# Graph network on one core: the first layer's table lookup issued ahead of a wait, and 57 rounds of rows gathered early instead of 53

### What does this kernel compute?

```python
h = relu(layernorm(x))
# L0: graph convolution with degree norms
xs = h * (out_deg ** -0.5)[:, None]
agg = zeros_like(h).at[dst].add(xs[src])
x = x + agg * (in_deg ** -0.5)[:, None]
h = relu(layernorm(x))
# L1: encoders, two message-passing steps, decoder; _mlp = silu(x@w0+b0)@w1+b1
n = _ln(_mlp(h, node_enc))
e = _ln(_mlp(edge_attr_8, edge_enc))
for s in range(2):
    ce = concatenate([e, n[src], n[dst]], axis=-1)
    e = e + _ln(_mlp(ce, edge_blk[s]))
    agg = segment_sum(e, dst)
    n = n + _ln(_mlp(concatenate([n, agg]), node_blk[s]))
return x + _mlp(n, dec)
```

### Which lines change?

In `first_layer`, TensorE's `look(n.back(2))` is moved from behind `sums` and `turn` to the place ahead of the wait for the one-hots, and inside `look` the wait is for the masked product of the round before (`of_top_ok`) in place of its sum (`x_ok`). `AHEAD` goes from 53 to 57.

```diff
-AHEAD = 53
+AHEAD = 57
...
                 def look(n):
                     if not n.exists():
                         return
                     wait(pe, hot_ok, n)
-                    wait(pe, x_ok, n.back(1))
+                    wait(pe, of_top_ok, n.back(1))
...
                     turn_in(n)
                     second(n.back(2))
                     encode(n.back(1))
+                    look(n.back(2))
                     wait(pe, oh_ok, n.back(2))
                     sums(n.back(4))
                     turn(n.back(4))
-                    look(n.back(2))
```

### What does the profiler show before the change?

One profiled execution on the slowest core, in us unless ns is written; L12 is line 12 of the kernel. 1 busy time (PEld: TensorE's weight loads), 2 busy tenths in 40 slices (PEclk: granted clock), 3 DMA queues, 4 the chain that ended last, 5 costly groups with the idle time before them and its releaser, 6 DMA issues. The chain is left out here.

```text
span 11178.7 us, 218509 instructions
## 1 busy us (share of the span) xinstructions
PE 8379.5 (75%) x59358; PEld 6693.7 (60%) x59358; DVE 7328.7 (66%) x17464; ACT 5692.5 (51%) x10097; POOL 8200.7 (73%) x8631
## 2 busy tenths in 40 slices
PE   5678888877777788888899999866666666666666
PEld 4567777777777566666666666544444444444444
DVE  9989999888888677777788888633333333333333
ACT  0146666555555466666666666544444444444444
POOL 6767777777775477777777777677777777777776
PEclk9789999988888899999999999888888888888888
DMA  3322222232222344444444444433333333333332
GB/s 75 62 46 53 53 52 54 53 54 53 53 53 52 79 108 108 109 109 109 110 118 118 118 118 118 104 69 69 69 69 69 69 69 72 72 72 71 72 72 58
DMA packets 1434785, 870.02 MB, mean 78 GB/s; under 512 B 972677, under 2 KB 1126294, under 8 KB 1433407
## 3 DMA queue, kind: packets, MB, share of 16 engines
q1 hardware_dynamic: 1016930, 595.89, 19.6%
q0 software_dynamic: 275392, 215.29, 13.0%
q10 hardware_dynamic: 141744, 50.91, 1.9%
HBM read 628.49 MB, written 248.64 MB: 78 GB/s over the span
## 5 line engine op out<-in xcount | busy, mean ns | idle before, releaser
L2512 POOL DMA_INDIRECT edge_blk_g<-sender_part,idx_all x3128 | 2951.4, 944 | 998.4 <-issue 953.0
L2103 POOL DMA_INDIRECT edge_blk_g<-sender_part,idx_all x2741 | 2592.4, 946 | 1026.0 <-issue 834.6
L170 POOL DMA_INDIRECT gather_ring<-sender_x,idx_all x2422 | 2297.0, 948 | 774.0 <-issue 768.8
L2566 PE MATMUL edge_blk_hps<-ident,edge_blk_g 128*128 128x128 f32 x3128 | 619.6, 359 | 1433.2 <-DMA edge_blk_g<-sender_part,idx_all 1433.2
L2566 PEld LDWEIGHTS edge_blk_hps<-ident,edge_blk_g 128*128 128x128 f32 x3128 | 521.9, 252 | 1758.6 <-DMA edge_blk_g<-sender_part,idx_all 1758.2
L2654 DVE SCALAR_TENSOR_TENSOR agg<-edge_blk_aggps,vecs,agg 64x64 f32 x782 | 221.4, 283 | 1700.8 <-PE edge_blk_aggps L2528 1621.2
L1656 PE MATMUL fl_aggps<-fl_ohb,fl_gx 128*96 128x64 f32 x6256 | 664.4, 263 | 622.9 <-DVE fl_ohb L1792 620.0
L2596 ACT ACTIVATE edge_blk_h<-edge_blk_hps,vecs 128x512 f32<-128x512 f32 x391 | 268.6, 687 | 1588.0 <-PE edge_blk_hps L2566 1588.0
L1732 ACT ACT_TABLE_LOAD x782 | 1003.3, 1283 | 113.6 <-PEq L97 99.9
L1656 PEld LDWEIGHTS fl_aggps<-fl_ohb,fl_gx 128*96 128x96 f32 x6256 | 609.7, 176 | 695.6 <-DVE fl_ohb L1792 580.9
L2582 ACT ACT_TABLE_LOAD x782 | 1003.3, 1283 | 30.0 <-ACTq L1167 16.3
(11 more groups left out here) (353 smaller groups left out, 19768.3 us busy)
## 6 DMA issues: line engine op xcount, KB each, us to landing
edge_blk_e<-edge_state SPq DMA_DIRECT2D x782, 256.0 KB
edge_state<-fl_e SPq DMA_DIRECT2D x391, 256.0 KB
edge_blk_dlb<-local_dst SPq DMA_DIRECT2D x1564, 64.0 KB
edge_state<-edge_blk_new SPq DMA_DIRECT2D x391, 256.0 KB
edge_blk_g<-sender_part,idx_all POOLq DMA_INDIRECT x5869
gather_ring<-sender_x,idx_all POOLq DMA_INDIRECT x2422
edge_blk_win<-receiver_part SPq DMA_DIRECT2D x1564, 16.0 KB
fl_attr<-attr_slots SPq DMA_DIRECT2D x391, 32.0 KB
```

Source lines behind the costliest of these rows:

```text
L170: pool.indirect_dma_start(out=gr[:, n % RING, ring_place(j), :], out_offset=None, in_=table, in_offset=bass.IndirectOffsetOnAxis(ap=idx_al ...
L2103: pool.indirect_dma_start(out=g[n % QUAD][:, i, 64 * c:64 * c + 64], out_offset=None, in_=ps_d, in_offset=bass.IndirectOffsetOnAxis(ap=idx ...
L2512: pool.indirect_dma_start(out=g[n % QUAD][:, i, 64 * c:64 * c + 64], out_offset=None, in_=ps_d, in_offset=bass.IndirectOffsetOnAxis(ap=idx ...
L2566: ins = nc.tensor.matmul(h_ps[n.half][:, P * i:P * i + P], g[n.b][:, i, :], ident[:, :], start=False, stop=i == TILES - 1)
```

### What were the times without the change?

| what | before |
|---|---|
| median of 3 runs | 11167.2 us |
| the profiled execution: its time, its span | 11180.52 us, 11178.7 us |
| granted TensorE clock, mean of the span | 0.898 |
| busy in 1000 to 1200 us: PE, DVE, ACT, POOL | 161.03, 180.71, 122.20, 151.24 us of 200 |
| busy in 2000 to 3000 us: PE, DVE, ACT, POOL | 794.33, 813.79, 523.13, 756.50 us of 1000 |
| granted clock in 1000 to 2000 us, in 2000 to 3000 us | 0.98, 0.89 |
| first and last gather into the ring | 46.2, 3565.7 us |
| first and last copy out of the ring (`take`) | 628.3, 3714.8 us |

### What did the forecast say?

VectorE was taken to set the pace where the change acts. Minus 65 us behind the sums, plus 32 us at low clock and 0 for the gathers made near minus 30 us: 11138 us, 8 times in 10 between 11070 and 11190.

### Faster or slower?

Change in run time: -0.31%.

The kernel with the change takes 11131.77 us (9 runs, 11129.69 to 11139.59), the kernel before beside it 11169.61 us (9 runs). By the medians that is 38 us less. The ratio of the two kernels' times is 0.9969, with a 95% interval of 0.9959 to 0.9979, so the gain is small but clear of the scatter.

A forecast was written before the change was run, and what follows sets the result against it.

The forecast's parts named there:

- The early rounds gain nothing, since the lookup fills the time between the masked product and the one-hots: First layer's early 192 rounds: a 1.69 us lookup just fills the 1.67 us window, so rounds stay at about 7.1 us.
- At a low clock the sums come later, in some 40 rounds by 0.8 us, 32 us lost: Later 195 rounds: at granted clock 0.89, about one in five has a 2.49 us lookup, delaying the sums; 32 us lost.
- The node pieces and the next masked product give 50 to 80 us: Late rounds: VectorE loses about 105 us over 1740 us behind the lookup; half to three quarters counted as gain.
- 28 more gathers (57 rounds gathered early in place of 53) fill GpSimd's gap ahead of the first layer without moving the stage's end by more than 1 us: Ahead of the first layer: gathers at 1.25 us, 35 us in all, fit GpSimd's 36.09 us gap; this half gives 0.
- Gathering bounds nothing, so a fuller ring gives nothing: First layer: last gather starts 149 us before the last ring copy; would count only if rounds became over 0.7 us shorter.

### Why was the prediction right on the time, and wrong on one half of the change?

The forecast was 11138 us and faster; measured were 11131.77 us, 38 us under the kernel before. The main cause of the outcome: in the later half of the first layer's rounds of the kernel before, TensorE did the table lookup ahead of the node encoder's pieces, and VectorE, which sets the pace, waited for those pieces and, over ScalarE, for the root behind them. With the lookup out of their way the later rounds took 1609.5 us in place of 1669.6 us. (These are single profiled executions. The two with the lookup in its old place took 1669.6 and 1652.7 us there, the four with it ahead 1603.5 to 1614.2 us.) Putting the lookup merely behind the node pieces, still behind the sums, gave 37.3 us (11132.48 us); moving it ahead of the one-hots, with the gathers left as they were, gave 49.6 us (11120.22 us).

- **The early rounds gain nothing, since the lookup fills the time between the masked product and the one-hots: right.** 196 rounds took 1413.6 us in place of 1416.9 us. TensorE's wait of 1.4 us a round looked like room, but with the lookup ahead it only moved to the masked product (1.29 us). Making the lookup wait for the sum behind the masked product as well, some 0.85 us later, cost 573 us in its one run: rounds of 7.0 us became rounds of 7.8 and 9.3 us in turn, so the window has no slack.
- **At a low clock the sums come later, in some 40 rounds by 0.8 us, 32 us lost: right in kind, with both factors off.** The rounds with a lookup over 2.0 us in the later half were 67 in the kernel before, not the 40 that were read off the granted clock, and they fell to 38 with the change, which was not foreseen. The price of 0.8 us came from one lookup of 2.49 us, where 11 of the 12 long ones in 1000 to 2000 us took 3.01 or 3.02 us. In the later rounds with a lookup over 2.0 us VectorE now waits 1.78 us for the sums, against 0.50 us in the others, some 1.3 us each. Against the kernel before, the wait for the sums over the later rounds rose by 16 us only (119.9 to 136.0 us), as it shrank in the other rounds (0.68 to 0.50 us).
- **The node pieces and the next masked product give 50 to 80 us: right in size, partly by other rows.** Over the later rounds VectorE's three waits for node matmuls (16.9, 13.5 and 8.9 us) went to none and its wait for ScalarE's root went from 44.0 to 22.9 us, while its wait for ScalarE's squares rose from 11.0 to 18.0 us. But the 25.9 us in 1300 us that VectorE sat idle ahead of the masked product, which the prediction put down to the lookup, are for the most part not its own: 18.5 us are left after. They come once in 16 rounds, at the same place of the loop over node tiles, with no releaser in the profile ("issue"); each was 2.7 to 3.4 us before and is 2.0 to 2.1 us after.
- **28 more gathers (57 rounds gathered early in place of 53) fill GpSimd's gap ahead of the first layer without moving the stage's end by more than 1 us: this step failed.** The gap of 36.09 us was counted as free to its last microsecond, and 28 gathers at 1.25 us, 35 us, were put into it. They took 38.8 us. The first layer's first copy came at 642.0 us in place of 628.3 us. From GpSimd's last gather to the next stage's first one, 10.6 to 11.2 us pass; in the kernel before they lay hidden behind VectorE, which ended at 601.1 us and still ends at 601.4 us. With 56 rounds in place of 57 the first copy came at 630.4 us. The term should have been plus 13 us by the start of the first layer; by the medians it was 11.6 us beside the moved lookup (11131.77 less 11120.22 us) and 8 us, not quite clear of the scatter, with the lookup in its old place (11177.64 us).
- **Gathering bounds nothing, so a fuller ring gives nothing: right.** With 53 rounds gathered early the last gather started at 3573.6 us and the last copy at 3647.2 us; VectorE waited for no gathered rows.

So that the total came within 7 us was luck in part, as two errors had opposite signs: the move of the lookup was put at 65 less 32 us (33 us, of which the forecast of 11138 us counts 29) and gave 49.6 us, the 57 rounds were put at nothing and cost 11.6 us. The clock rose from 0.89 to 0.94 in the later rounds, which invites the reading that the clock brought the gain; the version with the lookup behind the node pieces had 0.91, with 54 long lookups in the later rounds in place of 67, and still gave three quarters of the gain, and the kernel with the 57 rounds alone had 0.91 too and gained nothing. What remains open is how much of the other 12 us is the clock and how much is VectorE's masked product, which in that version waited 23.8 us for the lookup.

The Trainium skill, in "TensorE: Matmul & The Clock Gate", section "A second HAM failure mode: psum-queue depth-cycling", tells of another kernel, with bf16 matmuls, whose clock swung between its two levels as TensorE idled briefly and often between groups of matmuls. The trace of before agrees in kind: in 1000 to 2000 us no wait of TensorE was longer than 1.62 us, yet a lookup of 3.02 us in place of 1.69 us came back in most cases every 13 or 14 rounds.

### What carries over to other kernels?

A wait of an engine is room for other work only from the moment that work's own inputs are there: lay the earliest start and the latest end side by side, as here 1.67 us for a lookup of 1.69 us. In an in-order queue look not only at what the moved work fills but at what stood behind it: here the gain was in the short pieces that other engines waited for. A gap ahead of a barrier is not free to its end; what follows the last transfer before the barrier (here 11 us) has to fit in it too. And a gain of 0.3% is smaller than it looks in one profile against another: the same later rounds differed by 10 and 17 us between two executions here.

### What did the runs show of the hardware?

TensorE's clock differed with where its wait stood, though the wait was about as long in sum. In 1000 to 2000 us TensorE waited 194.4 us for the one-hots before and 183.2 us for the masked product after, was busy 805.61 and 810.60 us, and had the clock at 0.98 and 1.00, with 12 and no lookups over 2.0 us. The profiles of the other kernels agree: 13 to 17 such lookups in that stretch in the three with the lookup behind the sums there, none in the two with it ahead and waiting for the masked product. It was worth little: with the lookup ahead only in the later rounds, 196 early rounds with 27 long lookups took 6 us more than with 3, less than the 10 us by which two executions of the same later rounds differed. In the profile's row of the granted clock in 40 slices of 279 us the early rounds read 9 in both, as a tenth is too coarse; the later rounds differ, in slices 9 to 13. Before:

```profile
PEclk9789999988888899999999999888888888888888
```

After:

```profile
PEclk9789999999999899999999999888888888888888
```

ScalarE changed its table twice a round at 1283 ns each, and the next activation started 0.01 us after the load ended (2679.63 + 1.28, then 2680.92 us). The load itself started 0.02 us after the activation before it had ended (2678.92 + 0.69 us). The Trainium skill, "ScalarE: Activation LUTs", section "What ACT_TABLE_LOAD costs", gives the same 1283 ns for the load; it adds a drain of about 1380 ns to each change, which no row ahead of the load or behind it shows here.
